# A language-model tower kernel: the opening without 22 products on TensorE whose results are not read

## The edit

The helper `keep_busy` and its four calls go: 5 products ahead of the one-hot products, 9 and 3 around a sum, 5 ahead of the output product of group 0. Nothing else is changed.

```diff
-            def keep_busy(ps, n):
-                for i in range(n):
-                    mm(ps[:, :], identh[:, :], oht[:, 0:DM], start=True, stop=True)
-
             pe.wait_ge(s_con, 4)
...
             mm(psZ[:, 0:P], vneg[:, 0:1].broadcast_to([P, P]), identh[:, :], start=False, stop=True).then_inc(s_fb, 1)
-            keep_busy(psX, 5)
             pe.wait_ge(s_pm, 1)
...
             mm(psZ[:, 1:2], ones[0:1, :], upm[0:1, :], start=True, stop=True).then_inc(s_sum, 1)
-            keep_busy(psS, 9)
             pe.wait_ge(s_scl, 2)
             pe.wait_ge(s_ss, 3)
             mm(psZ[:, 2:4], ones[:, :], ssq[:, VL:GA + 1], start=True, stop=True).then_inc(s_sum, 1)
-            keep_busy(psS, 3)
...
             unseen_counted(3, bank[0])
-            keep_busy(psU[0], 5)
             attention_out(0, 0, psA)
```

## The computation

```python
h = _L0_tok_ref(x, emb_table, norm_weight, proj_weight)      # gather, RMS norm, 512x512 projection, RMS norm
h = h + _L0_attn_ref(_layernorm(h), Wq, bq, Wk, bk, Wv, bv, Wo, bo)   # 16 heads of 32, causal softmax
h = h + _L0_ffn_ref(_layernorm(h), gate_w, up_w, down_w, expert_weight, gamma, beta)
# ffn: square(relu(h @ up)) @ down + (h @ expert) * sum(top-2 of h @ gate), then layer norm
```

## Where the time went without the edit

| | before |
|---|---|
| median of 3 runs | 554.33 us |
| profiled execution, its own time | 555.99 us |
| its span | 554.2 us |
| mean granted TensorE clock | 0.984 |
| TensorE busy | 534.1 us (96%) |
| VectorE busy | 340.8 us (61%) |
| ScalarE busy | 260.7 us (47%) |
| TensorE's share of the chain that ended last | 77% |

### Profiler output for the unedited kernel

The page is one execution under the profiler, slowest core; times in us unless marked ns, Lnnn a source line. Parts: engine busy times, 40 slices in busy tenths (PEclk is TensorE's granted clock), DMA queues, the critical chain, the costliest instruction groups (busy, mean ns, idle before and its releaser), DMA issues.

```text
span 554.2 us, 10533 instructions
## 1 busy us (share of the span) xinstructions
PE 534.1 (96%) x4288; PEld 357.8 (65%) x4288; DVE 340.8 (61%) x600; ACT 260.7 (47%) x431; POOL 230.3 (42%) x210
## 2 busy tenths in 40 slices
PE   7898989999999999999999999999999999999995
PEld 4765576656765676657665676567665766667773
DVE  6877887868873568435953577455843595354215
ACT  1756546853564155534652356415653465233231
POOL 3413230464545545544745454554634474020002
PEclk9977999999999999999999999999999999999998
DMA  8948410201113021301212120302130121000101
GB/s 258 415 165 285 174 41 1 79 0 40 59 30 108 0 75 41 117 1 46 71 41 78 38 58 20 118 2 72 44 116 0 40 76 40 1 1 1 38 1 39
DMA packets 19760, 39.21 MB, mean 71 GB/s; under 512 B 3488, under 2 KB 4096, under 8 KB 19072
## 3 DMA queue, kind: packets, MB, share of 16 engines
q1 hardware_dynamic: 16672, 33.03, 17.6%
q0 software_dynamic: 1792, 4.33, 2.8%
q10 hardware_dynamic: 1248, 1.18, 0.6%
HBM read 32.93 MB, written 5.60 MB: 70 GB/s over the span
## 4 chain that ended last, share of the span: by engine, by line
PE 77%; DVE 11%; issue 4%; ACT 3%; POOL 3%; DMA 1%; ACTq 0%; DVEq 0%; POOLq 0%
PE bank L1470 26%; PE bank L1460 25%; PE bank L1508 7%; PE bank L1429 6%; PE bank L1370 5%; DVE up_raw L904 2%; DVE sq_hl L1005 1%; PE bank L1273 1%; DVE rz L940 1%; DMA ex_raw<-in_proj_t 1%; PE bank L1227 1%; POOL stage L430 1%; PE bank L1416 1%; PE bank L1409 1%; PE bank L1444 1%
## 5 line engine op out<-in xcount | busy, mean ns | idle before, releaser
L1005 DVE TENSOR_TENSOR sq_hl<-sqr,sq_hl 128x512 f16<-128x512 f32 x64 | 56.4, 882 | 98.5 <-ACT sq_hl L549 98.5
L1470 PE MATMUL bank<-up_raw,sq_hl 128*128 128x512 f16 (+1 forms) x510 | 110.3, 367 | 1.1 <-DVE up_raw L904 1.1
L667 ACT ACTIVATE relu<-bank 128x512 f32<-128x512 f32 x64 | 38.0, 593 | 135.1 <-PE bank L1460 135.1
L437 POOL TENSOR_TENSOR ph<-stage,ph 128x512 f16<-128x512 f32 x48 | 59.9, 1248 | 88.2 <-ACT stage L630 88.1
L1470 PEld LDWEIGHTS bank<-up_raw,sq_hl 128*128 128x128 f16 x510 | 49.1, 98 | 52.3 <-issue 1.7
L1460 PE MATMUL bank<-xt,dn_raw 128*128 128x256 f16 x576 | 70.8, 273 | 0.0
L430 POOL TENSOR_TENSOR stage<-lnc,stage 128x512 f32<-128x512 f32 x48 | 63.5, 1339 | 7.3 <-DMA stage<-tok_max 7.2
L1460 PEld LDWEIGHTS bank<-xt,dn_raw 128*128 128x128 f16 x576 | 55.8, 98 | 8.0 <-issue 1.7
L629 ACT ACTIVATE ph<-stage 128x512 f16<-128x512 f32 x48 | 30.0, 626 | 53.1 <-DVE stage L931 53.0
L423 POOL TENSOR_TENSOR yt_hl<-yn,yt_hl 128x512 f16<-128x512 f32 x15 | 18.2, 1216 | 78.3 <-ACT yt_hl L549 78.3
L931 DVE SCALAR_TENSOR_TENSOR stage<-bank,inv,stage 128x512 f32<-128x512 f32 x48 | 35.8, 745 | 19.4 <-PE bank L1370 19.4
(11 more groups left out here) (255 smaller groups left out, 818.1 us busy)
## 6 DMA issues: line engine op xcount, KB each, us to landing
stage<-tok_max SPq DMA_DIRECT2D x48, 256.0 KB, 3.4
up_raw<-in_up SPq DMA_DIRECT2D x4, 1024.0 KB, 16.9
dn_raw<-in_down SPq DMA_DIRECT2D x2, 2048.0 KB, 13.5
out_rows<-fin SPq DMA_DIRECT2D x14, 256.0 KB, 2.0
ex_raw<-in_proj_t ACTq DMA_DIRECT2D x4, 256.0 KB, 6.7
dn_raw<-in_wq SPq DMA_DIRECT2D x1, 1024.0 KB, 8.4
dn_raw<-in_wk SPq DMA_DIRECT2D x1, 1024.0 KB, 12.7
ph<-in_wv SPq DMA_DIRECT2D x1, 1024.0 KB, 14.9
```

The lines of the kernel that those rows point to most:

```text
L437: nc.gpsimd.tensor_tensor(ph[:, 1, pr, :], stage[:, i % STAGES], ph[:, 0, pr, :], ALU.subtract).then_inc(s_pl, 1)
L667: nc.scalar.activation(relu[:, n % 2], psU[n % 2][:, :], ACT.Relu, scale=2.0 ** -(XSHIFT + RSHIFT)).then_inc(s_relu, 1)
L1005: nc.vector.tensor_tensor(sq_hl[:, n % RING, 1], sqr[:, n % 2], sq_hl[:, n % RING, 0], ALU.subtract).then_inc(s_sl, 1)
L1470: last = mm(dst, sq_hl[:, n % RING, h, t], dn_w(2 * i + half_, b)[:, cols], start=i == 0 and half_ == 0 and h == b, stop=i == UNITS - 1 an ...
```

## A guess before measuring

The prediction took TensorE to bound the opening as much as any engine, the removed products at most holding its clock. Weighted by chances, 0.3 + 1.1 + 0.9 = 2.3 us of loss gave 556.7 us, range 553.5 to 560.0.

## On the chip

Change in run time: +0.43%.

| | before | after |
|---|---|---|
| median of 11 runs each | 553.67 us (550.3 to 555.51) | 555.87 us (554.85 to 558.06) |
| ratio, 95% interval | | 1.0043 (1.0023 to 1.0064) |
| profiled execution, its own time | 555.99 us | 554.86 us |
| its span | 554.2 us | 553.0 us |
| its mean granted clock | 0.984 | 0.985 |

A forecast was written before the change was run, and what follows sets the result against it.

The forecast's parts named there:

- the first place: Without the five products ahead of the one-hot products, the clock may fall over the projections: plus 1.8 us, chance 0.6.
- the last place: Without the five ahead of group 0's output product, a clock fall there costs 1.7 to 2.7 us, chance 0.4.
- the products shorten no link themselves: All 22 unread products run only while TensorE would wait anyway, so removing them shortens no link in the chain.
- The 3.5 us at half speed: Part of a half-speed stretch perhaps lying on the projections, 7.5 us long and on the path: plus 1.8 us.
- the middle: Around the sum, before the scores: the clock falls with or without the twelve products, perhaps earlier, for plus 0.3 us.

## Review

### Why the prediction came out right

The forecast was 556.7 us, range 553.5 to 560.0, as a small loss through TensorE's clock. The median is 555.87 us, a loss of 2.2 us against the new median of before (553.67 us) and of 2.4 us by the ratio of 1.0043. The direction, the size (2.3 us; added to 554.33 us it gives 556.6, not 556.7) and the mechanism hold; how the sum was divided doesn't. That the total came out so close is in part luck: the term of the first place was too large and that of the last place too small, and the two misses about cancel. Each ratio below is to the kernel before, timed beside it.

**The main cause.** Without the five products ahead of the output product of group 0, the clock falls to 1.2 GHz at that product: it was down from 58.9 to 62.35 us, and the product began at 59.12. Its 24 products took 5.35 us before and 6.93 us after, and the path that sets the end became 1.57 us longer there. Leaving out those five alone gave 1.0035 (1.0016 to 1.0054), 0.9 to 3.0 us, most of the whole loss. What is left of the 2.4 us, some 0.8 us, is within the noise of the ratios or belongs to the other places; no trace shows it. Across seven profiled executions, the three whose last five products were missing or one column wide took 6.93, 6.88 and 7.04 us, and the kernels that had them, the kernel before included, took 5.35, 5.35, 5.35 and 5.36 us. The Trainium skill says in "TensorE: Matmul & The Clock Gate" (Part 1, The HAM clock gate) that a gate sets TensorE's clock by how busy it has been, at 1.2 or 2.4 GHz; the traces agree, with 0.50 and 1.00 as the only two levels in all seven.

**Right: the products shorten no link themselves.** They ran while TensorE waited; from the sum's products to the first scores it took 6.51 us with the middle twelve and 6.59 without. With all 22 kept but one column wide, the ratio was 1.0035 all the same: what they did was work for the clock, not order or count of instructions.

**Wrong in size: the last place.** The prediction put 1.7 to 2.7 us on a fall there, with a chance of 0.4. It fell in all three profiled executions of kernels that lacked the work, and cost 1.5 to 1.7 us in each. So the chance was too low: by the ratio alone a mean loss of 0.9 us or more, at 1.6 us for a fall, asks for a fall in over half of the executions (an estimate). One-column products and then 1.4 us of nothing were given a smaller chance than 1.7 us of work in 4.8 us at the first place, where the fall came in one of four; the two were weighed the wrong way round. The cost lay at or under the lower end of what was put: the clock was down for about 3.4 us in each of the three, and a loss of 2.7 us, the upper end, would take 5.4 us at half speed.

**Wrong in size: the first place.** The prediction put 1.8 us there, with a chance of 0.6, and so made it the largest term. Leaving out those five alone gave 1.0006 (0.9984 to 1.0028). Where a fall was caught, in the kernel with only the last five put back, it cost 2.56 us, more than said (the projections and the products around them); but of four profiled executions in which these five were missing or one column wide only that one shows it. One in four of 2.56 us would be an estimate of 0.6 us, from four executions and no firmer than that. The term's mistake was to take one stretch in which the clock fell as a rule for another with about as little work. The 3.5 us at half speed that it counted on were too few where the fall did come: there the clock was down for 6.8 us.

**Small: the middle.** The forecast was that the clock falls there with or without the twelve products, possibly earlier, for plus 0.3 us. It fell in all seven profiled executions, at about 44.8 us in the kernel before and 41.9 in the kernel after. The stretch with the tiny products grew by 0.08 us. The scores behind were faster, as the clock was back at 48.7 us instead of 51.6, but that isn't the twelve products' doing: counted from the two products that turn the maxima to the end of the scores, executions that have all twelve took 9.09, 7.66 and 7.65 us, and those without them or with one-column ones 7.89, 7.91, 7.88 and 9.01 us. Leaving the twelve out alone gave 1.0013 (0.9994 to 1.0032), and the mean span of the core was the same with and without them (552.95 us).

**What was missed.** The two single profiles could not carry the sum. In the traces the moments at which the clock changes move from one launch to the next, with nothing changed in the instructions ahead of them. In one execution of the kernel before they came at about 27.7 and 34.5 us, in one of the kernel without the middle twelve, whose instructions are the same up to there, at about 31.8 and 35.2 us. These falls are worth as much as the change: from the score table to the column sum's products, where no product was removed in any kernel, the stretch took 11.94 to 12.49 us in the three executions that had the clock down there for 3.4 us, 13.61 to 13.75 in the three with 6.8, and 16.07 in the one with 10.2, of which 2.00 were a wait for a DMA. The last four products for the values, in the kernel before and in the one without the first five:

```profile
36.33 1.96 PE L1318 MATMUL bank<-ph,relu 128*128 128x512 f32 x4
```

```profile
36.58 3.76 PE L1317 MATMUL bank<-ph,relu 128*128 128x512 f32 x4
```

The Trainium skill states in "TensorE: Matmul & The Clock Gate" (Part 1, The HAM clock gate) that the window over which activity is watched is free-running and isn't reset when a kernel starts; the moments above agree with that, though no run here tests it. A place with little work is therefore a chance of a fall and not a fall, and a chance needs several executions or a ratio of many runs. Behind about 3.2 us with nothing wider than one column, as at the output product, the fall came in each of three executions, and behind 2.2 us of nothing at the first place in one of four.

**What stays open.** The two ratios for the other places (1.0006 and 1.0013) and the one for the kernel with only the last five put back (1.0019, 0.9999 to 1.0040) all include nothing and all lie on the side of a loss. Whether the first seventeen products bring 0 or about 1 us on average wasn't settled. Nor is it known that the clock falls at the output product in every execution of a kernel without the last five. Their twelve runs alone had a mean clock of 0.9857 against 0.9873, lower by 0.0016, while 3.4 us at half speed in each would lower it by 0.0031 (an estimate); the scatter of single runs, 0.003, is too large to decide.

### What to carry to other kernels

A product whose result nobody reads can earn its place on TensorE, but only ahead of a long run of products on the critical path, and only if it streams columns: here five of 22 bring most of what all bring. A low granted clock isn't a loss by itself: with the nine and three products around the sum left out alone, the mean clock was lowest of the three single removals (0.9828) and the time hardly moved. In the kernel before the clock was also down from 549.9 us to the end, when TensorE's last product was done at 547.5 us. When the difference is some 2 us and the moments of clock changes wander from launch to launch, read one trace for the length of a group at both clocks, and let the ratio of many runs say how often it is paid.

### What the runs showed of the hardware that was not expected

The granted clock reads 1.00 from the start of every trace, but the first products run at half speed under it. The embedding projection (eight products, 128x512 in float32) of the kernel after, and of the kernel before, by line (durations in ns, minimum, median and maximum):

```profile
L1255 PE MATMUL bank<-ex_raw,lnz x8: 592/869/1222, 7.4 to 12.4; 128*128 128x512 f32 x8
```

```profile
L1259 PE MATMUL bank<-ex_raw,lnz x8: 592/592/697, 7.4 to 11.0; 128*128 128x512 f32 x8
```

In the kernel after, four products were slow, until about 11.1 us, and stretched the work to 5.54 us; with both kernels alike up to that point, it is the launch that differs. The transposes just ahead, in the kernel with one-column products and in the kernel before, show the same at 6 us:

```profile
L1227 PE MATMUL bank<-ident,yn x4: 273/273/278, 5.7 to 6.1; 128*128 128x128 f32 x4
```

```profile
L1227 PE MATMUL bank<-ident,yn x4: 421/421/421, 5.8 to 6.5; 128*128 128x128 f32 x4
```

273 ns is what they take at full clock later in the kernel before (272 ns at 15 us). The slow 421 ns are also what this form took at a granted clock of 0.50, at 15.3 us in the kernel with only the last five put back. So the start at half speed ended before 5.7 us in one execution and at about 11.1 us in another, and the first product behind the projection began between 10.96 and 12.85 us in the seven profiled executions, of kernels that are all alike up to it. Nearly 2 us of spread in a kernel of 554 us come from the start alone, about as much as the whole effect of the change. The column of the granted clock reads 1.00 all the while; only the duration of a known form shows it.

TensorE was also counted busy for all of 26 to 28 us in the kernel before, from 26.6 us on with products one or two columns wide, and the clock fell at 27.7 us:

```profile
26.00:28.00 2.00, 2.00 (x63) 1.88 (x57) 1.95 (x6) 1.41 (x2) 0.00 (x0) 0.92 1.00 400
```

So here a busy share of one did not keep the clock up while the products were one or two columns wide. The kernel with 22 one-column products, which lost as much as the one without them, points the same way.
